# Transposing the halo rows by DMA instead of on TensorE in a windowed-attention layer

### Which function is being tuned?

```python
xn = _layernorm(x, axis=-1)
q, k, v = (proj(Wq), proj(Wk), proj(Wv))          # xn @ W.T, 16 heads of 128
scores = jnp.einsum('bhsd,bhtd->bhst', q, k) * SCALE
scores = SOFTCAP * jnp.tanh(scores / SOFTCAP)
allowed = (j <= i) & (i - j < WINDOW)              # WINDOW = 1024
p = jax.nn.softmax(jnp.where(allowed, scores, finfo.min), axis=-1)
s = (p @ v) @ Wo.T
bw = jnp.where(w >= 0, 1.0, -1.0) * mean(abs(w), per row)
g = _silu(xn @ bw.T + bias)
return x + s * g
```

### What was edited?

Tiles 8 to 15 are no longer transposed by TensorE and copied by ScalarE. SyncE starts one DMA transpose for each, from `xn_tm` straight to `xn_fm`, and counts them in a new semaphore, `xtr_dma`. Each waits until its tile is normalised and the transpose before it has landed. Those of tiles 8 and 9 are issued between and after the last two loads of x, the rest behind them. GpSimd waits for `xtr_dma` before it reuses a halo tile's buffer, and the halo's v tiles wait for it too. The small constant loads move from tile 8's copy to tile 7's.

```diff
     def follow0(T):
         if T == 0:
             return (2, 3)
-        return (T + 3,) if T <= 12 else ()
+        return (T + 3,) if T <= 4 else ()
...
     def prog_sync(e):
+        def halo_transpose(t):
+            e.wait_ge(S["xn_done"], t + 1)
+            if t >= 9:
+                e.wait_ge(S["xtr_dma"], 16 * (t - 8))
+            e.dma_start(out=xn_fm[:, :, x_row(t):x_row(t) + 128], in_=xn_tm[:, t % NXT],
+                        transpose=True).then_inc(S["xtr_dma"], 16)
+
         for t in range(16):
             if t >= NXB:
                 e.wait_ge(S["xn_done"], t - NXB + 1)
             e.dma_start(out=xbuf[t % NXB][:], in_=xs[x_row(t):x_row(t) + 128, :]).then_inc(R["x_ld"][t % NXB], 16)
+            if t >= 14:
+                halo_transpose(t - 6)
+        for t in range(10, 16):
+            halo_transpose(t)
...
-            if t >= NXT:
+            if t >= NXT + 8:
+                e.wait_ge(S["xtr_dma"], 16 * (t - NXT - 7))
+            elif t >= NXT:
                 e.wait_ge(S["xtr_mm"], 2 * (t - NXT + 1))
...
-                e.wait_ge(S["xev"], 8 * a + 4 * i + 4)
+                if a < 2:
+                    e.wait_ge(S["xev"], 8 * a + 4 * i + 4)
+                else:
+                    e.wait_ge(S["xtr_dma"], 16 * (4 * (a - 2) + 2 * i + 2))
                 v_tile(0, T, 2 * ((a + 2) % 4) + i)
...
-                if t == 8:
+                if t == 7:
 
                     e.dma_start(out=tri[:], in_=trih).then_inc(S["const_ld"], 16)
```

More of the change, by code:

```diff
@@ L29 @@
 SEMS = (
-    "ident_ld", "const_ld", "half_set", "x_st", "x_mv", "x_rstd", "x_nmr", "xn_done", "xtr_mm", "xev",
+    "ident_ld", "const_ld", "half_set", "x_st", "x_mv", "x_rstd", "x_nmr", "xn_done", "xtr_mm", "xtr_dma", "xev",
     "ones_set", "proj_mm", "ev_act", "ev_dve", "s_mm", "tanh_done", "exp_done", "mask_done",
```

### Where does the old version spend its time?

How to read it: one execution, slowest core, us unless ns; L and a number is a source line. 1 busy time by engine, 2 the same in 40 slices (tenths; PEclk the granted TensorE clock), 3 DMA queues, 4 the chain that set the end, 5 groups by cost and what they waited for, 6 DMA issues and landing times.

```text
span 972.8 us, 16290 instructions; the slowest of 8 cores (962.8 to 972.8 us)
## 1 busy us (share of the span) xinstructions
PE 930.4 (96%) x6432; PEld 572.7 (59%) x6432; DVE 352.0 (36%) x749; ACT 355.0 (36%) x373; POOL 117.7 (12%) x129
## 2 busy tenths in 40 slices
PE   0799999999999999999999999999999999999898
PEld 0666548756854875685487558648745554444343
DVE  3662023223332322333232233323236555333343
ACT  1355154434435443443545344354436631100000
POOL 2673000000000000000000000000013434400000
PEclk9999999999999999999999999999999999999899
DMA  8997084343243435324443433333240536489941
GB/s 228 291 288 142 1 152 81 61 98 68 54 81 83 79 59 103 71 50 76 88 78 59 103 67 54 75 88 56 38 93 6 93 59 175 82 149 191 219 144 76
DMA packets 40522, 98.73 MB, mean 101 GB/s; under 512 B 20224, under 2 KB 20480, under 8 KB 33280
## 3 DMA queue, kind: packets, MB, share of 16 engines
q0 software_dynamic: 5760, 41.95, 27.0%
q1 hardware_dynamic: 34112, 55.59, 20.4%
q10 hardware_dynamic: 576, 0.17, 0.1%
HBM read 127.05 MB, written 8.39 MB: 139 GB/s over the span
## 4 chain that ended last, share of the span: by engine, by line
PE 91%; DMA 6%; DVE 1%; ACT 1%; issue 1%; POOL 0%; DVEq 0%; SPq 0%; ACTq 0%; POOLq 0%
PE pr_ps L333 23%; PE pr_ps L323 23%; PE pr_ps L342 11%; PE pr_ps L443 11%; PE pr_ps L456 7%; PE o_ps L377 7%; PE s_ps L362 5%; DMA y<-out_st 4%; DMA xbuf<-xs 2%; PE s_ps L315 1%; PE s_ps L365 1%; ACT xn_fm L466 1%; DVE om L667 0%; PE pr_ps L435 0%; DVE out_st L672 0%
## 5 line engine op out<-in xcount | busy, mean ns | idle before, releaser
L475 ACT ACTIVATE s_ps<-s_ps 128x1024 f32<-128x1024 f32 x144 | 145.4, 1010 | 348.9 <-PE s_ps L362 206.3
L333 PE MATMUL pr_ps<-wring,xn_fm 128*128 128x256 bf16 x2048 | 236.7, 275 | 5.9 <-ACT xn_fm L466 5.9
L323 PE MATMUL pr_ps<-xn_fm,wring 128*128 128x512 bf16 x1024 | 231.0, 379 | 0.0
L333 PEld LDWEIGHTS pr_ps<-wring,xn_fm 128*128 128x128 bf16 x2048 | 200.9, 99 | 37.5 <-issue 6.4
L323 PEld LDWEIGHTS pr_ps<-xn_fm,wring 128*128 128x128 bf16 x1024 | 99.2, 98 | 111.6
L481 ACT ACTIVATE ebuf<-s_ps 128x1024 bf16<-128x1024 f32 x144 | 147.6, 1025 | 21.2 <-ACT s_ps L475 0.8
L456 PE MATMUL pr_ps<-wring,o_fm 128*128 128x512 bf16 x512 | 113.4, 385 | 5.3 <-DVE om L667 5.2
L342 PE MATMUL pr_ps<-xn_fm,wring 128*128 128x512 bf16 x512 | 114.6, 379 | 0.0
L443 PE MATMUL pr_ps<-wring,xn_fm 128*128 128x512 bf16 x512 | 113.6, 379 | 0.1
L603 DVE CAST k_fm<-pr_ps 128x512 bf16<-128x512 f32 x56 | 38.7, 692 | 181.2 <-PE pr_ps L323 181.2
L606 DVE CAST v_aug<-pr_ps 128x512 bf16<-128x512 f32 x56 | 38.7, 692 | 145.3 <-PE pr_ps L333 145.3
(11 more groups left out here) (44 smaller groups left out, 440.8 us busy)
## 6 DMA issues: line engine op xcount, KB each, us to landing
xbuf<-xs SPq DMA_DIRECT2D x16, 1024.0 KB, 18.3
nat<-wfr SPq DMA_DIRECT2D x32, 512.0 KB, 5.6
wring<-wv POOLq DMA_DIRECT2D x8, 1024.0 KB, 11.2
wring<-wk POOLq DMA_DIRECT2D x8, 1024.0 KB, 10.7
wring<-wq POOLq DMA_DIRECT2D x8, 1024.0 KB, 10.9
wring<-wf POOLq DMA_DIRECT2D x8, 1024.0 KB, 9.9
wring<-wo POOLq DMA_DIRECT2D x8, 1024.0 KB, 16.9
xr<-xs SPq DMA_DIRECT2D x32, 256.0 KB, 10.4
```

The costliest lines, as they stand in the source:

```text
L323: m = e.matmul(pr_ps[:, T % 2], w[:, dk, oc * 128:oc * 128 + 128], xn_fm[:, dk, nb * 512:nb * 512 + 512], start=(dk == 0), stop=(dk == 15))
L333: m = e.matmul(pr_ps[:, T % 2, c * 256:c * 256 + 256], xn_fm[:, dk, rows:rows + 128], w[:, dk], start=(dk == 0), stop=(dk == 15))
L475: e.activation(s_ps[:, b:b + 2], s_ps[:, b:b + 2], AF.Tanh, scale=float(SCALE / CAP)).then_inc(S["tanh_done"], 1)
```

### How long did it take before?

| | before |
|---|---|
| median of 3 executions | 969.45 us (969.42 to 973.01) |
| profiled execution | 974.33 us |
| its span on the slowest core | 972.8 us |
| PE busy | 930.4 us (96%) |
| ACT busy | 355.0 us (36%) |
| DVE busy | 352.0 us (36%) |
| POOL busy | 117.7 us (12%) |
| PE, all transposes of row tiles (L315) | 18.4 us busy |
| share of PE in the chain that ended last | 91% |

### Faster or slower?

New time over old: 1.0173, so slower.

The changed kernel took 988.29 and 989.33 us; beside it the kernel before took 969.42 to 973.01 us (median 970.98 us). The ratio is 1.0173, 95% interval 1.0146 to 1.020, so about 17 us are lost.

The account below looks back on a forecast made before the run. The prediction took TensorE to set the pace from about 63 us to the end. 24 us of added waiting less 7 us of removed transposes gave +17 us, so 986 us, range 966 to 1010 us.

Parts of the forecast that it names:

- The gain of 7 us from transposes taken off TensorE: Opening, TensorE: removing eight groups of 16 transposes saves 0.88 us a group, 7 us in all.
- 6 us a transpose alone, 6 to 9 us apart beside traffic, the last landing between 118 and 139 us: Opening's eight DMA transposes: 6 us each on an idle queue, 6 to 9 us apart, last landing 118 to 139 us.
- Other traffic only as a margin: Opening's DMA transposes: other traffic only makes them more than 6 us; later second-group weights are hidden in the wait.
- A wait of 24 us at the last tiles: Opening's halo tiles: last need, 101 us, missed by 17 to 38 us, taken as 24 us of idle TensorE.
- The first landing near 76 us, as it sits in the queue between loads of x: Opening, SyncE's queue: first transpose, issued near 58 us, sits between the last two x loads, landing near 76 us.
- The other side, 3.5 us apart and no wait: Opening's transposes 3.5 us apart from 76 us, last landing about 101 us: 962 us; faster by over 0.5%: chance 0.15.

### Why was the prediction right?

It forecast 986 us, and the kernel took 988.3 and 989.3 us. The main cause of the outcome: TensorE, which sets the pace to the end, waits in the opening for halo tiles whose DMA transposes come one after the other and, beside weight loads, slowly. On the slowest core it waits 14.6 us in four places, and the tiles behind these waits take 8.5 us more than they would at full speed, against 7 us gained. With the same transposes, but nothing that reads them early and no weight load beside them, the kernel took 968.25 us against 972.80 us before; as changed it is 1.73% slower. Either alone didn't turn the loss into a gain: without the weight loads the ratio was 1.004, without the early reading 1.0068, where the exponentials waited instead.

That 986 us comes so near is in part luck. The sum was +24 us of waiting less 7 us gained. The transposes alone were priced some 12 us too high (seven at 6 us in place of 4.3 us), the traffic that added about 15 us to their chain had no term of its own, and the slow tiles behind the waits were left out.

- **The gain of 7 us from transposes taken off TensorE.** Right. With nothing that reads the halo early and no weight load beside the transposes, the second group of heads starts at 114.3 us in the mean of the cores, against 121.5 us before: 7.2 us. Of these, 4.6 us arrive in the time; where the rest goes is open.
- **6 us a transpose alone, 6 to 9 us apart beside traffic, the last landing between 118 and 139 us.** The last lands at 121.3 us, inside and near the low end. Alone a 128x2048 tile takes 4.3 us, not 6. The mean distance of the landings is (121.3 - 75.8) / 7 = 6.5 us, made of five at 4.3 to 5.0 us and two at 11.0 and 11.5 us: inside the range, but as a mixture that was not foreseen. The Trainium skill, in "DMA: Bandwidth & Descriptors" under "Latency and other measured facts", gives 261 GB/s as the effective rate of a DMA transpose with a non-contiguous middle dimension; an estimate from it would be 2.0 us for the tile's 524 KB. The trace differs: 4.3 us from issue to landing and 119 GB/s with one under way.
- **Other traffic only as a margin.** This step failed. The prediction gave traffic no term of its own and said that the second group's weights would come later and be hidden. They come later and do harm: held back by the buffers, the k and v weights start at 78 and 94 us, in the middle of the transposes (before: 72.6 and 79.7 us). With these two loads put behind the last transpose, the ratio falls from 1.0173 to 1.004, so about 13 of the 17 us hang on them. One transpose beside the last load of x still took up to 8.1 us there.
- **A wait of 24 us at the last tiles.** Mis-sized, with a part missing. The last v tile of the halo starts at 121.6 us on the slowest core, where with the gain it would have at 101 us: 20.5 us. The missing part is the clock: on that core TensorE comes out of each of its four waits, 3.3 to 4.0 us long, at the lower of its two levels, 1.2 GHz, for a part of the tile or all of it (granted clock 0.50 in the stretch after the first), and the last of these tiles takes 6.31 us, not 3.66: 2.7 us. 20.5 + 2.7 - 7 = 16.2 us, by which the second group starts later on that core (138.1 us, before 121.9 us; in the mean of the cores 14.0 us). With matmuls put into the waits, a tile behind a filled wait took 3.66 us and one behind 3.46 us of idle time 5.16 us. That agrees with the Trainium skill, "TensorE: Matmul & The Clock Gate", "HAM oscillation", by which a wait for DMA lets the clock fall and the next tile starts slowly. It doesn't come at every wait, though: of the 30 tiles behind a wait for a transpose on the eight cores, 25 took 5.0 to 6.6 us and five, behind waits of 2.8 to 3.5 us, took 3.65 us.
- **The first landing near 76 us, as it sits in the queue between loads of x.** The time was right (75.8 us; issued at 55.1 us, not near 58), the reason not borne out. Issued from ScalarE's own queue at 58.5 us, the first landed at 81 us: its issue was held 18.05 us, while the DMA engines were 99% busy. So the place in SyncE's queue isn't needed for the delay. That the full engines are its cause fits, but isn't shown, as no run took the loads away.
- **The other side, 3.5 us apart and no wait.** Even without weight loads they stand 4.3 us apart, as each waits for the one before to land. With that wait taken away, the second group started 10.7 us earlier than in the changed kernel, at a ratio of 1.009.

### What carries over to other kernels?

Moving work from the engine that sets the pace to DMA gains only where the data is needed late: compare the time of need with a chain of landings, first landing plus count times spacing, and price the spacing beside the traffic of that stretch, not alone. Look at what the moved work sets free or holds back: here a buffer released later pushed weight loads onto the very transfers that were awaited. And where the matmul engine will wait a few us, allow for a slow tile behind the wait: here it cost 1.4 to 2.9 us in 25 of 30 cases.

### What did the runs show of the hardware that was not expected?

- A DMA transpose and a plain load share the engines badly. Alone, transposes of 128x2048 keep them 62% busy at 119 GB/s; with two of them and one weight load under way they showed full for 26 us at 65 GB/s, and the issue of one was held 25.36 us.
- The issue of a DMA transpose can hold its engine: about 1.8 to 2.0 us when the DMA engines have room, 16.6 us (SyncE) and 18.05 us (ScalarE) when the loads of x fill them.
- Starting the transposes from ScalarE in place of SyncE didn't make the first land sooner (81 us against 75.8 us), and cost 20.23 us of waiting for ScalarE's copies. The Trainium skill says the same of transfers in general ("DMA: Bandwidth & Descriptors", "Rules for kernel authors"): spreading over issuing engines adds no bandwidth, as all use the same 16 DMA engines.
